# Six small moves in a two-layer graph kernel: projection, support bank, x in parts, last cell and tail

## The diff under test

x comes in six parts instead of four transfers used as three batches, with groups of A between them, and x tiles 4 to 7 are normalised by ScalarE instead of VectorE; the gat weights load later; one warm-up product fewer; the reciprocal-root refinement takes two instructions fewer. The last `take_u` moves ahead of the wait for the last store and the clearing of the buffers. The first support chunk accumulates in bank 7 instead of bank 3, and the fill is 64 tiles instead of 62, split otherwise. The edge cell of the last chunk does its products at it = 21 instead of 23, its later steps stay. In the tail the reset gate's products of the node cell are split by halves ahead of most of the transposing products, candidate and update gate alternate by halves, and SyncE stores the second half.

```diff
-BATCHES = ((0, 8), (8, 16), (16, 32))
+BATCHES = ((0, 4), (4, 8), (8, 12), (12, 16), (16, 24), (24, 32))
-FILL_Z, FILL_U, FILL_E, FILL_G = 2, 22, 14, 24
+FILL_Z, FILL_U, FILL_E, FILL_G = 2, 20, 18, 24
-WARM = 16
+WARM = 15
...
-    plan, done, s, pause = [], {}, FILL, 3
+    plan, done, s, pause = [], {-1: FILL // NT - 1}, FILL, 3
...
 def edge_at(c):
-    return 20 if c < NC - 1 else 23
+    return 20 if c < NC - 1 else 21
+def cell_at(c):
+    return edge_at(c) + (2 if c == NC - 1 else 0)
...
+        sup_bank = lambda c: bank[SUP if c else IN_N]
...
-        ON_DVE, ON_ACT = (*range(4, 12), *range(20, 28)), (*range(0, 4), *range(12, 20), *range(28, 32))
+        ON_DVE, ON_ACT = (*range(8, 12), *range(20, 28)), (*range(0, 8), *range(12, 20), *range(28, 32))
...
-            for b in range(2):
-                sp.dma_start(x_raw[:, b * QT:(b + 1) * QT, :], x_v[:, b * QT:(b + 1) * QT, :]).then_inc(x0_in[b], 16)
+            load_x(0)
             load1(0, 0)
+            load_x(1)
             load1(0, 1)
-            load_x(0)
-            sp.dma_start(wT[:, :, :], ins["gat_WT"].rearrange("k e d -> e k d")).then_inc(v_in, 16)
-            sp.dma_start(av[:, :], ins["gat_a"]).then_inc(v_in, 16)
+            load_x(2)
             load1(0, 2)
             load1(0, 3)
-            load_x(1)
+            load_x(3)
             load1(0, 4)
-            load_x(2)
+            load_x(4)
...
-                    if ahead == 2 * RING1:
+                    if ahead == RING1 + 1:
+                        load_x(5)
+                    if ahead == RING1 + 3:
+                        load_projection()
+                    if ahead == 2 * RING1 + 2:
                         load_constants()
...
+            sp.wait_ge(part_ot, 2)
+            sp.dma_start(out_v[NC - 1][:, 2:4, :], ot[:, HALVES[1]].rearrange("p (q d) -> p q d", q=2)).then_inc(out_stored, 16)
...
-                    if s % NT == 0 and s > 0:
+                    if s % NT == 0 and s // NT > 1:
                         pe.wait_ge(sup_taken, s // NT)
...
-                    last = nc.tensor.matmul(bank[SUP][:, :], h[:, it, :], edges,
+                    last = nc.tensor.matmul(sup_bank(s // NT)[:, :], h[:, it, :], edges,
...
-            products(0, range(0, 4))
+            products(0, range(0, 10))
             pe.wait_ge(v_in, 32)
...
-                        hidden(1, NC - 1).then_inc(hid_done, 1)
+                        hidden(1, NC - 1, HALVES[0]).then_inc(hid_done, 1)
...
-                for q in range(QT):
-                    nc.tensor.matmul(y_bank(q), y_edge[:, q * P:(q + 1) * P], ident[:, :], start=(q % 2 == 0), stop=False)
+                turned(0, y_edge, ident[:, :], True, False)
+                pe.wait_ge(part_es, 1)
+                nc.tensor.matmul(bank[R_BANKS[0]][:, HALVES[0]], wih[:, 1, 0, :], es[:, HALVES[0]], start=False, stop=True).then_inc(part_r, 1)
+                nc.tensor.matmul(bank[R_BANKS[1]][:, HALVES[0]], whh[:, 1, 0, :], hTc[(NC - 1) % 2][:, HALVES[1]], start=True, stop=False)
+                pe.wait_ge(part_es, 2)
+                nc.tensor.matmul(bank[R_BANKS[1]][:, HALVES[0]], wih[:, 1, 0, :], es[:, HALVES[1]], start=False, stop=True).then_inc(part_r, 1)
...
+            last_candidate(0)
             act.wait_ge(part_z, 1)
+            last_z(0)
+            last_candidate(1)
+            last_z(1)
+            act.wait_ge(part_ot, 1)
+            act.dma_start(out_v[NC - 1][:, 0:2, :], ot[:, HALVES[0]].rearrange("p (q d) -> p q d", q=2)).then_inc(out_stored, 16)
...
-                own.step(nc.vector.tensor_tensor(inv, inv, var, ALU.mult))
-                own.step(nc.vector.tensor_tensor(root, inv, root, ALU.add))
-                own.step(nc.vector.tensor_scalar(root, root, 0.5, None, ALU.mult))
+                own.step(nc.vector.scalar_tensor_tensor(inv, inv, 0.5, var, ALU.mult, ALU.mult))
+                own.step(nc.vector.scalar_tensor_tensor(root, root, 0.5, inv, ALU.mult, ALU.add))
...
+            dve.wait_ge(a1_used_pe, NG1 * NC)
+            take_u(NC - 1)
             dve.wait_ge(x1_stored, 16 * NC)
             own.step(nc.vector.memset(mvU[:, 0, :, 18:32], 0.0), wait=False)
...
-            dve.wait_ge(a1_used_pe, NG1 * NC)
-            take_u(NC - 1)
             dve.wait_ge(u_ready, NC)
...
-                if it == edge_at(c) + 3:
+                if it == cell_at(c) + 3:
                     dve.wait_ge(ni_done, 2 * c + 1)
                     hidden_n(0)
...
                 for i, part in enumerate(HALVES):
                     dve.wait_ge(part_cand, i + 1)
-                    own.step(nc.vector.tensor_tensor(mix[:, part], hTc[(NC - 1) % 2][:, part], cell_n[:, part], ALU.subtract), wait=(i == 1))
-                for i, part in enumerate(HALVES):
+                    own.step(nc.vector.tensor_tensor(mix[:, part], hTc[(NC - 1) % 2][:, part], cell_n[:, part], ALU.subtract))
                     dve.wait_ge(part_tz, i + 1)
```

More of the change, by code:

```diff
@@ L79, in support_plan, with batch_of @@
         plan.append(range(first, s))
-    assert s == NS
+    assert s == NS and FILL % NT == 0
     return plan, done
+def batch_of(t):
+    return next(i for i, (first, end) in enumerate(BATCHES) if first <= t < end)
 def edge_at(c):
-    return 20 if c < NC - 1 else 23
+    return 20 if c < NC - 1 else 21
+def cell_at(c):
+    return edge_at(c) + (2 if c == NC - 1 else 0)
 def own_at(c):
@@ L300, in build @@
         bank = [ctx.enter_context(nc.psum_tensor(f"bank{i}", [P, CH], F32)) for i in range(8)]
+        sup_bank = lambda c: bank[SUP if c else IN_N]
         y_bank = lambda q: bank[Y_BANKS[q // 2]][:, q % 2 * P:(q % 2 + 1) * P]
-        xin_done = [sem(f"xin_done{i}") for i in range(3)]
+        x_in = [sem(f"x_in{i}") for i in range(ROUNDS)]
         w0_in = sem("w0_in")
-        x0_in = [sem(f"x0_in{b}") for b in range(2)]
         consts_in = sem("consts_in")
@@ L408, in load_x @@
             def load_x(i):
-                part = slice((i + 1) * 8, (i + 2) * 8)
-                sp.dma_start(x_raw[:, part, :], x_v[:, part, :]).then_inc(xin_done[i], 16)
+                part = slice(*BATCHES[i])
+                sp.dma_start(x_raw[:, part, :], x_v[:, part, :]).then_inc(x_in[i], 16)
             def load1(jc, g):
@@ L414, in load1, with load_projection @@
                 sp.dma_start(ring1[:, n % RING1, :, :], aT_v[jc, :, g * GRP1:(g + 1) * GRP1, :]).then_inc(a1_in[n % RING1], 16)
-            for b in range(2):
-                sp.dma_start(x_raw[:, b * QT:(b + 1) * QT, :], x_v[:, b * QT:(b + 1) * QT, :]).then_inc(x0_in[b], 16)
+            load_x(0)
             load1(0, 0)
+            load_x(1)
             load1(0, 1)
-            load_x(0)
-            sp.dma_start(wT[:, :, :], ins["gat_WT"].rearrange("k e d -> e k d")).then_inc(v_in, 16)
-            sp.dma_start(av[:, :], ins["gat_a"]).then_inc(v_in, 16)
+            load_x(2)
             load1(0, 2)
             load1(0, 3)
-            load_x(1)
+            load_x(3)
             load1(0, 4)
-            load_x(2)
+            load_x(4)
+            def load_projection():
+                sp.dma_start(wT[:, :, :], ins["gat_WT"].rearrange("k e d -> e k d")).then_inc(v_in, 16)
+                sp.dma_start(av[:, :], ins["gat_a"]).then_inc(v_in, 16)
             def load_constants():
@@ L580, in support @@
                     if s % NT == NT - 1:
-                        pe.wait_ge(s_used, G + 1)
-                        pe.sem_inc(sup_done, 1)
-            products(0, range(0, 4))
+                        if in_ring(s):
+                            pe.wait_ge(s_used, G + 1)
+                            pe.sem_inc(sup_done, 1)
+                        else:
+                            last.then_inc(sup_done, 1)
+            products(0, range(0, 10))
             pe.wait_ge(v_in, 32)
@@ L591, in _ @@
                 last.then_inc(v_done, 1)
-            products(0, range(4, NG1))
+            products(0, range(10, NG1))
             for jc in range(1, NC):
@@ L654, in guards_of_first @@
                 pe.wait_ge(gdiag_ready, 1)
+                pe.wait_ge(sup_taken, 1)
                 nc.tensor.transpose(bank[7][0:HEADS * NT, 0:P], nguard, ident[:, :]).then_inc(grows_done, 1)
@@ L664, in guards_to_rows, with hidden @@
                 pe.wait_ge(nat_ready, 1)
+                pe.wait_ge(sup_taken, 1)
                 nc.tensor.transpose(bank[7][0:HEADS * NT, P:2 * P], rden, ident[:, :]).then_inc(rows_done, 1)
-            def hidden(cell, c):
+            def hidden(cell, c, r_cols=slice(0, CH)):
                 for gate, b in enumerate((GATE_R, GATE_Z, HID_N)):
-                    last = nc.tensor.matmul(bank[b][:, :], whh[:, cell, gate, :], hTc[c % 2], start=True, stop=(gate == 2))
+                    cols = slice(0, CH) if gate else r_cols
+                    last = nc.tensor.matmul(bank[b][:, cols], whh[:, cell, gate, :], hTc[c % 2][:, cols], start=True, stop=(gate == 2))
                 return last
@@ L742, in all_tiles @@
```

(89 more changed lines are left out.)

## The program it belongs to

```python
h = relu(layernorm(x))
x = x + relu(adj @ (h @ W) + b)                       # first layer
h = relu(layernorm(x))                                # second layer, on h
A = adj without its diagonal d
support = A @ h
edge = gru(support, h, edge weights)                  # "edge cell"
for k in range(3):                                    # three attention heads
    hW = h @ gat_W[k]
    hp, hm = (A > 0) @ hW, (A < 0) @ hW
    e_plus, e_minus = leaky([hp, hm] @ a[k]), leaky([hm, hp] @ a[k])
    att = softmax(where(A > 0, e_plus, where(A < 0, e_minus, -9e15)))
    heads += (att * A) @ hW
node = gru(heads / 3, h, node weights)                # "node cell"
return x + d * edge + d * node
```

## The kernel as it stood

| | |
|---|---|
| median of 3 runs | 1287.0 us (1285.27 to 1287.06) |
| profiled execution | 1287.68 us, span 1285.9 us |
| granted TensorE clock | 0.999 |
| TensorE busy | 1273.3 us, 99% of the span |
| VectorE busy | 1032.0 us, 80% |
| ScalarE busy | 685.4 us, 53% |
| share of the chain that ended last | PE 94%, DVE 3%, DMA 2%, issue 1% |

### Profiler output for the unedited kernel

One profiled execution on the slowest core, in us unless ns is written; L12 is line 12 of the kernel. 1 busy time (PEld: TensorE's weight loads), 2 busy tenths in 40 slices (PEclk: granted clock), 3 DMA queues, 4 the chain that ended last, 5 costly groups with the idle time before them and its releaser, 6 DMA issues.

```text
span 1285.9 us, 11637 instructions
## 1 busy us (share of the span) xinstructions
PE 1273.3 (99%) x3774; PEld 576.8 (45%) x3774; DVE 1032.0 (80%) x1682; ACT 685.4 (53%) x1015; POOL 32.4 (3%) x36
## 2 busy tenths in 40 slices
PE   8999999999999999999999999999999999999998
PEld 5444444444444444444444444444444444444444
DVE  7465666752796979798979889798979797997996
ACT  6656565300464646555645556465556464564663
POOL 0000000000000000000000000000000000000000
PEclk9999999999999999999999999999999999999999
DMA  9888889846637335333633443454326334533100
GB/s 307 309 309 306 301 304 308 307 148 237 228 135 234 124 129 164 131 134 118 215 139 115 162 170 113 145 164 147 119 111 220 128 127 145 182 120 142 65 17 9
DMA packets 65366, 224.58 MB, mean 175 GB/s; under 512 B 6480, under 2 KB 16144, under 8 KB 57104
## 3 DMA queue, kind: packets, MB, share of 16 engines
q1 hardware_dynamic: 59360, 218.73, 48.9%
q10 hardware_dynamic: 5936, 5.03, 1.2%
HBM read 219.44 MB, written 4.29 MB: 174 GB/s over the span
## 4 chain that ended last, share of the span: by engine, by line
PE 94%; DVE 3%; DMA 2%; issue 1%; ACT 0%; ACTq 0%; POOL 0%; DVEq 0%; POOLq 0%; PEldq 0%
PE bank L646 51%; PE bank L550 15%; PE bank L576 14%; PE bank L634 3%; PE bank L670 3%; PE bank L681 2%; PE bank L676 1%; DMA ring<-in_adjT 1%; PE bank L683 1%; DVE work L1103 1%; DVE vecs L1104 1%; PE bank L538 1%; PE bank L558 0%; DMA big<-guard_scratch 0%; DVE big L1390 0%
## 5 line engine op out<-in xcount | busy, mean ns | idle before, releaser
L646 PE MATMUL bank<-big,h 128*128 128x512 f32 x1536 | 693.0, 593 | 2.1 <-DVE big L1390 0.9
L937 ACT ACTIVATE big<-big,vecs 128x512 f32<-128x512 f32 x768 | 496.2, 712 | 288.8 <-DVE big L1382 238.5
L1390 DVE TENSOR_TENSOR big<-big 128x1536 f32<-128x1536 f32 x256 | 447.4, 1748 | 17.3 <-ACT big L937 17.3
L646 PEld LDWEIGHTS bank<-big,h 128*128 128x128 f32 x1536 | 290.7, 190 | 372.0 <-issue 363.3
L1382 DVE TENSOR_SCALAR big<-big,caps 128x512 f32<-128x512 f32 x768 | 332.5, 486 | 9.1 <-ACTq L929 8.6
L576 PE MATMUL bank<-ring,h 128*128 128x512 f32 x484 | 239.2, 593 | 0.9 <-ACT sup L888 0.9
L550 PE MATMUL bank<-ring,S 128*128 128x512 f32 x512 | 221.8, 593 | 1.9 <-DMA ring<-in_adjT 1.9
L821 ACT ACTIVATE big<-ring 128x1024 fp8e4<-128x1024 f32 x128 | 131.1, 1053 | 50.7 <-DMA ring<-in_adjT 48.8
L550 PEld LDWEIGHTS bank<-ring,S 128*128 128x128 f32 x512 | 96.4, 190 | 120.7 <-issue 114.8
L576 PEld LDWEIGHTS bank<-ring,h 128*128 128x128 f32 x484 | 90.5, 190 | 109.7 <-issue 109.7
L945 ACT ACTIVATE S<-bank,small 128x512 f32<-128x512 f32 x30 | 19.0, 684 | 126.4 <-PE bank L681 126.4
(11 more groups left out here) (178 smaller groups left out, 407.3 us busy)
## 6 DMA issues: line engine op xcount, KB each, us to landing
ring<-in_adjT SPq DMA_DIRECT2D x249, 512.0 KB, 4.8
big<-in_adjT SPq DMA_DIRECT2D x64, 1024.0 KB, 4.6
big<-rden_scratch SPq DMA_DIRECT2D x8, 768.0 KB, 11.3
big<-guard_scratch SPq DMA_DIRECT2D x7, 768.0 KB, 8.4
big<-in_adjT SPq DMA_DIRECT2D x7, 512.0 KB, 7.1
x_scratch<-work ACTq DMA_DIRECT2D x8, 256.0 KB, 5.3
big<-x_scratch SPq DMA_DIRECT2D x8, 256.0 KB, 4.2
out<-big ACTq DMA_DIRECT2D x7, 256.0 KB, 5.1
```

What stands on the lines that cost most here:

```text
L646: last = nc.tensor.matmul(bank[k][:, :], h[:, it, :], wgt[:, T % RING, k, :], start=(it == 0), stop=(it == NT - 1))
L937: nc.scalar.activation(expo[:, T % 2, k, :], args[:, T % 2, k, :], ACT.Exp, bias=scores[:, it, k:k + 1]).then_inc(e_ready, 1)
L1390: nc.vector.tensor_tensor(wgt[:, T % RING, :, :], expo[:, T % 2, :, :], edges[:, None, :].to_broadcast([P, HEADS, CH]), ALU.mult).then_inc ...
```

## Measured

About level: a run takes 0.43% less time than it did.

The changed kernel took 1281.55 us (median of 6 runs, 1281.04 to 1282.7) against 1287.03 us before (1285.27 to 1287.62, 6 runs): 5.5 us less, ratio 0.9957, 95% interval 0.9948 to 0.9967.

What follows compares the result with a forecast made beforehand. TensorE, busy 1273.3 of 1285.9 us, was taken to bound the kernel. Terms 0.5 + 1.7 + 1.2 + 1.4 = 4.8 us, less 0.5 us allowed for other waits, gave 1282.7 us, range 1280.8 to 1285.3.

Steps and rivals of the forecast that it cites:

- the start: At the kernel's start: 0.4 us from one fewer warm-up product and 0.1 us from DMA waits, 0.5 us in all.
- the last cell: Near the end: edge products two tiles sooner win most of TensorE's 0.92 us wait, half-width reset product 0.4 us; 1.2 us.
- the tail: Last chain: reset gate ahead of three transposed products 0.5 us, SyncE taking one store 0.6 us, halves in turn 0.3 us; 1.4 us.
- the 0.5 us that it took off for parts meeting another wait: Whole kernel: allowance of 0.5 us against the summed 4.8 us, for parts whose gain meets another wait.
- The fill: Behind the projection's last vector: 0.8 us from VectorE's wait and 0.9 us from the support copy, 1.7 us in all.
- the wait for the copy of the first support chunk: In the fill: a bank of its own for that chunk removes all of TensorE's 0.9 us wait.
- the wait for the last projection: In the fill: projecting before clearing buffers covers VectorE's 2.48 us wait; about half of TensorE's 1.6 us goes, 0.8 us.
- Early gains last: Main loop: what is won early should last, as TensorE paces the loop; no size of its own.
- waits on A: First chunk: only 0.1 us, since x still shares the queue and A supplies TensorE hardly faster than it is used.
- the store: Kernel's end: ScalarE issues two last stores one after the other in 1.57 us; SyncE taking one saves 0.6 us.
- The other term: Last chain: three transposed products move behind the reset gate, 0.5 us, and the halves in turn, 0.3 us.
- The rival: First chunk: x queued ahead of A starves TensorE some 7 us instead of 1.9 us, about 1288 us; slower 0.05.

## Review

### Why the prediction was right in direction and size, and wrong in some of its terms

The kernel became 5.5 us faster (1287.03 to 1281.55 us). It was predicted 4.3 us faster, 1282.7 us, with a range of 1280.8 to 1285.3 us that held the time. Its terms were off both ways and partly cancelled: the start gave 0.7 us more than it said, the last cell 0.4 us more, the tail 0.3 us less, and the 0.5 us that it took off for parts meeting another wait were not lost.

**The main cause.** No single part made it. With TensorE busy 99% of the span, the change took away idle time and repeated work of TensorE at four places, and gains early in the program lasted to the end. Besides the kernels before and after, six more were profiled, once each: four with one part of the change alone, one with the start part but the gat weights loaded early, and the changed kernel with both last stores issued by ScalarE. Means over the kernels that share a stretch give: first layer 1.2 us less (238.77 to 237.61 us, four kernels with the old start, three with the whole new one); fill and loop 1.7 us (986.13 to 984.45 us, five and three kernels); the last 13 steps 1.6 us (47.61 to 46.00 us); the chain of the tail 0.9 us (10.3 to 9.41 us); behind the last output 0.2 us (2.96 to 2.76 us, the least sure). The sum is 5.6 us against the 5.5 us measured. Put alone into the kernel before, the four parts took 1.04 us (start), 1.05 us (fill), 0.79 us (edge cell) and 1.52 us (tail) off its 1286.69 us, 4.4 us together; each of these ratios is uncertain by about 0.1%, 1.2 us, so the traces carry the split and not the medians.

**The fill: 1.7 us expected and 1.7 us found, in part by luck.** The prediction put 0.9 us on the wait for the copy of the first support chunk and 0.8 us on the wait for the last projection. The first came as it said: the wait, 0.86 us in all five kernels with the old fill, is gone, because the first chunk has a bank of its own. The second was read from the execution with the longest such wait. The projection no longer waits for a store to land, and TensorE's wait for it fell from 1.6 us in the kernel before to 0.8 us in the changed one; but the five kernels with the old fill have 0.77 to 1.56 us, 1.08 us on the mean, and the three with the new one 0.77 us on the mean. So beyond the two support tiles that leave this part of the fill, it gave 0.3 us and not 0.8 us. What made up for it is in the main loop, where the prediction counted nothing of its own. The two tiles, 1.7 us of products, are done in the fill, which became 0.5 us longer (98.93 to 99.43 us), and are missing from the loop, which became 2.2 us shorter (887.19 to 885.02 us). Some of that surplus is the end of a support chunk, where the step from the last product to the next is 0.74 us instead of 0.43 us: the loop holds six such ends instead of seven. The rest of it is not traced.

**Early gains last: right.** It could have been that VectorE paces the end of the loop and gives the gain back. With the fill alone TensorE's wait for late weights near the end stayed at 0.92 us, and the last 13 steps took 47.61 us as before.

**The last edge cell and the half-width product: right, a little too small.** 1.2 us was expected, 1.6 us came. With the cell's products two tiles sooner and nothing else, VectorE's wait of 2.41 us for them disappeared, and with it TensorE's 0.92 us of idle time; the last 13 steps took 1.19 us less, 0.27 us more than the idle time, since the products around the stop also followed one another more slowly. The half-width product gave the 0.4 us expected (0.41 us with the tail alone).

**The start: 0.5 us expected, 1.2 us found; the step that failed is what bounds it.** The prediction counted 0.4 us for one warm-up product fewer and 0.1 us for waits on A. In the four kernels with the old start the first real product comes at 8.45 to 8.53 us whether the 16 warm-up products end early or late; with the tail alone TensorE stood 0.7 us waiting for ScalarE's first normalised tile behind them. So the 16 warm-up products did not always set that start. In the kernel before, the first batch of x was eight tiles, two of the five transfers of x (not four, as said above); in the changed one it is four tiles, one transfer, and the root refinement in front of it takes one instruction fewer (not two). With that, the first normalised tile is there at about 6.9 us (6.47 us and a quarter of 1.65 us), and the first product follows the warm-up, between 7.27 and 8.36 us. But this is not what counts. In every kernel with the new start the first chunk's sum is copied 18.87 us after the last wait for A, in every one with the old start 19.25 us, wherever the first product lies. The gain is that this wait ends 0.8 us earlier on the mean (21.25 to 20.41 us), although it is now for the seventh group of A and not for the sixth, with 0.4 us less to do behind it: one group less, 1.7 us, and the products with the gat weights more, 1.3 us. So A came faster, for which the prediction counted 0.1 us, as x still shares the queue with A; that is the term that was too small. In the first 10 us the DMA engines moved 2.20 to 2.31 MB with the old start and 2.64 to 2.77 MB with the new one, and SyncE had issued the first five groups of A by 10.7 to 10.9 us and by 5.4 to 6.5 us. With the gat weights back in the head of the queue they still moved 2.68 MB, so the rest of the start part, x in parts with A between them, is enough for that; how much of the gain is the place of the gat weights stays open. The total of the waits for A did not show any of it, 1.9 us before and 2.2 us after.

**The tail: 1.4 us expected, 1.1 us found; the step that failed is the store.** The prediction read ScalarE's row of two stores, 1.57 us, as one issue behind the other, worth 0.6 us. But the second issue never waited for the first: in the kernel before, the first took 0.38 us and was over at 1282.80 us, the second half of the output was ready at 1282.91 us, and its issue began at 1282.94 us. That issue lasted 1.05 us, most of the row, and this held nothing up. With the second store put back on ScalarE its issue took 0.87 us and the stretch behind the last output 2.75 us; with SyncE issuing it these were 0.39 us and 2.86 us. The Trainium skill says in "DMA: Bandwidth & Descriptors", section "Issuing engines are not separate DMA queues", that issuing from several engines only saves the time on the sequencer that it takes to initiate the DMA; the trace agrees, and here the time saved on the sequencer, 0.5 us, gained nothing. The other term, the reset gate ahead of three transposed products and the halves in turn, was put at 0.8 us and gave 0.9 us (10.28 to 9.41 us with the tail alone); no run takes the two apart. The 0.2 us behind the last output that make up the 1.1 us are within the spread of kernels that are alike there, 0.24 us.

**The rival did not come.** Waits for A of some 7 us were the way to a slower kernel. They were 2.2 us in the changed kernel and 1.4 to 2.7 us in all four kernels with the new order of x and A, against 1.9 to 2.8 us in the four with the old one.

### What to carry to other kernels

Where one engine is busy nearly all the time, look for each wait in its list and ask what ends it last; here stretches worth 0.9 to 1.7 us each added up, and a second bank or an earlier order of the same work was enough. Where a stretch is bound by a supply, measure from the last wait on the supply to the end of the stretch, not from its start: an earlier start may be eaten by the next wait. A group row of the timeline spans from the first start to the last end, waits between included, and its last instruction need not hold anything up: look at the single instructions, and at what waits for their end, before a row's length is counted as a cost. And one execution can show the longest of several waits, as here 1.6 us where the mean was 1.1 us, so the size of a small term is better read from several traces.

### What was not expected of the hardware

The same warm-up products ran at different paces: 15 of them, 30 rows of the trace, took 5.27 us in the changed kernel, 5.79 us with the start part alone and 6.37 us with the gat weights early, and the 16 of the kernels with the old start took 5.61 to 6.50 us, while the granted clock is shown as 1.00, the level of 2.4 GHz, in these stretches. In the changed kernel 4 of the 30 fall into each half microsecond from 2.5 to 4 us, and 7 into each from 6 to 7 us. The Trainium skill says in "TensorE: Matmul & The Clock Gate", section "Part 1: The HAM clock gate (the "warmup" mystery)", that the number of slow products at a kernel's start differs from run to run. A pace that differs between kernels agrees with that, but the granted clock does not show it, and no run here shows the cause. In all eight kernels TensorE waited for A afterwards, and no run shows that the pace cost time.

The group of A that TensorE waits for last in the first chunk came at times up to 0.76 us apart in kernels with the same loads ahead of it (19.95, 20.56 and 20.71 us), and the end of the first layer differed with it (237.08, 237.91 and 237.84 us). It is as large as several of the gains told of here, and the reason why the start's term is the least sure of the large ones.
